# Four tables of tile 0 by one-hot matmuls, zeros written early, the top layer ahead of tile 2: a change to a one-core recommendation kernel

## The chip, the cores and the metric

One core of a Trainium2 chip runs the whole program. The metric is device time in microseconds (us) of one execution; three timed runs of the kernel before gave 463.9 us as their median (463.83 to 467.54). Five engines work side by side: TensorE (PE, its weight loads shown as PEld), VectorE (DVE), ScalarE (ACT), GpSimd (POOL) and SyncE (SP). Each works its own instructions off in order and waits for others by semaphores.

## The reference

A batch of 2048 rows has 26 ids each. Each id looks up a row of 32 floats in its own table; a two-layer cross network (CIN) multiplies the fields pairwise, and a three-layer top network follows.

```python
e = jnp.stack([tbl_0[ids[:, 0]], ..., tbl_25[ids[:, 25]]], axis=1)   # [2048, 26, 32]

def _cin_layer(x_prev, x0, W, b):
    return jnp.einsum('bik,bjk,hij->bhk', x_prev, x0, W) + b[None, :, None]
x1 = _cin_layer(e, e, W1, b1)          # 128 maps
x2 = _cin_layer(x1, e, W2, b2)         # 128 maps
z = jnp.sum(jnp.concatenate([x1, x2], axis=1), axis=-1)              # [2048, 256]
h = jnp.concatenate([z, dense_ctx], axis=1)
h = jnp.maximum(h @ W_top1 + b_top1, 0.0)
h = jnp.maximum(h @ W_top2 + b_top2, 0.0)
y = h @ W_top3                                                       # [2048, 1]
```

All in float32. Tables have 1000 to 125000 rows.

## The kernel before, in words

The batch is cut into 16 tiles of 128 rows (`TILES`), two to a block g; tile t = 2g + u uses buffer u of everything that is doubled: `E[u]` (gathered rows), `Q[u]` (operands and products; `Q[1]` lies in the tensor `shared`), `BD[u]` (the block-diagonal operand, L248), `ids_sb[u]`. Since x1 is never needed by itself, the kernel folds both CIN layers into weights `V` of 31 slabs once, at the start (V1 products L566, their copies L827 and L423, turned sums L604 and L607, scaled by `scale_quad`). Each tile then runs through these stages.

- **POOL** (L529) gathers one field of 128 rows with each indirect DMA (L538), in three groups of fields (`ARRIVAL`: 10 to 17, 18 to 25, 0 to 9). It knows only its own queue and the wait that `E[u]` is free. Six small tables (`LOOKUP`: fields 1, 5, 2, 3, 4, 7) are not gathered but looked up: DVE compares ids with row numbers to a one-hot matrix (`lookup_columns`, L1013), and PE multiplies it with the table, split in three bf16 parts (`lookup`, L646). For tile 0 this holds for the two fields of `FIRST` = (1, 5) alone (`lookup_first`, L651; its compare is L1170); the other four are gathered, so POOL issues 24 gathers for tile 0 and 20 for every later tile.
- **DVE** turns each group (`group_turned`, L1053), copies fields to PSUM (L1060) and forms products (`group_products`): the 64 cross products of the first and second group (L1064) and the pairs within these groups (nine instructions, L1070, their second operand read from PSUM) both after the second group has landed; then it reduces the looked-up rows (L1032, L1037), turns the third group, and forms that group's pairs (six instructions, L1070, both operands in SBUF). After them comes the one-hot compare for the next tile.
- **ACT** copies each turned group into `BD[u]` (`fill_blockdiag`, L891, four instructions a group). The zeros around the blocks are written once: for `BD[0]` by ACT (L824), for `BD[1]` by DVE (L1189). The tables of the lookup lie in `BD[1]` (`table_f32`) until they have been split by `round_parts` (L816) and `less_part` (L1007).
- **PE** runs four octets a tile, each of sixteen half-matmuls of rows 0 (L618) and sixteen of rows 1 (L632), then the lookup for the next tile, then the z sums with `V` (`z_sums`, L674, 62 rows). ACT copies each octet's sums out (L860 to L877) and z (`copy_z`, L898). The top network of block g - 1 is interleaved with the octets of block g: `top1` (L692 to L694, four chunks) in the even tile, `top2` (L702) in the odd one.
- **SP** loads weights and ids, moves the gram sums (L494, L498) and stores.

The order on each engine is written out by hand. PE, for instance, in the loop over blocks:

```python
        def even_tile(g):
            t = 2 * g
            octet(g, 0, t, 0)
            top1(g - 1, t, BOTH, bass.ds(BLK * (g - 1), BLK), (0, 1))
            octet(g, 0, t, 1)
            top1(g - 1, t, BOTH, bass.ds(BLK * (g - 1), BLK), (2, 3))
            octet(g, 0, t, 2)
            octet(g, 0, t, 3)
            lookup(t + 1, (s_h1c, M1 * g))
            z_sums(t, 0)
```

PE starts a tile when the fills are done (`s_q0`), which ACT does after DVE has turned the third group.

## Time and profile before

| | us |
|---|---|
| median of three timed runs | 463.9 |
| the profiled execution, its own time | 461.97 |
| its span in the trace | 460.1 |
| PE busy / weight loads | 445.2 / 426.7 |
| DVE / ACT / POOL busy | 329.8 / 330.2 / 315.4 |

The span runs from the first to the last instruction; 1.9 us of the execution lie around it. Times in rows are us from the span's start. "x16" after a group is the number of records in it; an fp32 matmul makes two records, so eight matmuls are x16. The bracket at a row's end is idle time before it and what ended it.

### The profile page before, as it was taken

The page shows a single profiled execution, that of the slowest core. Times are in us where ns is not written, and L with a number is a line of the kernel's source. Part 1 is how long each engine was busy: PE and PEld are TensorE (multiplying, and loading weights), DVE is VectorE, ACT ScalarE, POOL GpSimd, SP SyncE. Part 2 cuts the span into 40 slices and gives each one's busy share as a digit, 9 for nine tenths or more (in the row PEclk, how much of TensorE's full clock was granted, in tenths as well). Part 3 has the DMA queues.
Part 4 walks back from the last instruction along what each step waited for, and adds up shares of the span by engine and source line. Part 5 has one row for each costly group of instructions (what it writes and reads, how often), then busy time and mean ns, then how long its engine had stood idle before and what let it go on. Part 6 is the DMA issues. An engine that isn't in the chain of part 4 may idle for free.

```text
span 460.1 us, 11693 instructions
## 1 busy us (share of the span) xinstructions
PE 445.2 (97%) x4494; PEld 426.7 (93%) x4494; DVE 329.8 (72%) x512; ACT 330.2 (72%) x922; POOL 315.4 (69%) x328
## 2 busy tenths in 40 slices
PE   4999987999999999999999999999999999999997
PEld 4879987999999999999999999999999999999996
DVE  6569999694959497785959495967869495948000
ACT  4679755968776776778686777778676867677652
POOL 5787777777777777777777777777777777772000
PEclk9999997999999999999999999999999999999999
DMA  9552020111202020201111020202020110100000
GB/s 209 148 160 39 15 56 13 34 38 23 49 17 55 13 54 13 54 13 45 23 21 47 15 53 13 54 13 55 13 54 13 20 48 16 17 14 14 1 9 0
DMA packets 27305, 17.96 MB, mean 39 GB/s; under 512 B 11482, under 2 KB 24977, under 8 KB 27281
## 3 DMA queue, kind: packets, MB, share of 16 engines
q1 hardware_dynamic: 14688, 12.10, 9.2%
q0 software_dynamic: 10368, 5.33, 7.5%
q10 hardware_dynamic: 2224, 0.21, 0.4%
q8 instruction: 14, 0.23, 0.2%
q14 instruction: 11, 0.08, 0.1%
HBM read 15.81 MB, written 0.01 MB: 34 GB/s over the span
## 4 chain that ended last, share of the span: by engine, by line
PE 87%; DVE 8%; ACT 3%; issue 1%; DMA 1%; DVEq 0%; ACTq 0%
PE bank L632 24%; PE bank L674 23%; PE bank L618 15%; PE bank L646 7%; PE bank L702 6%; PE bank L692 3%; PE bank L693 3%; PE bank L566 2%; DVE one_hot_sb L1013 2%; ACT sums_sb L827 1%; DVE products_sb L1070 1%; PE bank L563 1%; DVE blockdiag_sb L1007 1%; PE bank L710 1%; PE bank L694 1%
## 5 line engine op out<-in xcount | busy, mean ns | idle before, releaser
L538 POOL DMA_INDIRECT embedding_sb<-tbl,idx_all_sb x324 | 315.2, 973 | 102.0 <-issue 98.4
L1013 DVE TENSOR_TENSOR one_hot_sb<-lookup_ids_sb,bank 125x2048 bf16<-125x2048 int32 (+1 forms) x30 | 115.2, 3881 | 0.0
L674 PE MATMUL bank<-sums_sb,shared_sb 128*128 128x128 f32 x992 | 114.6, 276 | 0.0
L674 PEld LDWEIGHTS bank<-sums_sb,shared_sb 128*128 128x128 f32 x992 | 112.0, 192 | 2.6 <-issue 2.6
L877 ACT ACTIVATE sums_sb<-bank 128x432 f32<-128x432 f32 x128 | 68.0, 531 | 41.4 <-PE bank L632 40.3
L869 ACT ACTIVATE sums_sb<-bank 32x96 f32<-32x96 f32 (+1 forms) x256 | 64.8, 253 | 3.0
L632 PE MATMUL bank<-blockdiag_sb,shared_sb 128*128 128x108 f32 x512 | 65.8, 283 | 0.0
L632 PE MATMUL bank<-blockdiag_sb,products_sb 128*128 128x108 f32 x512 | 64.5, 279 | 0.0
L632 PEld LDWEIGHTS bank<-blockdiag_sb,shared_sb 128*128 128x128 f32 x512 | 61.2, 196 | 0.0
L632 PEld LDWEIGHTS bank<-blockdiag_sb,products_sb 128*128 128x128 f32 x512 | 59.7, 192 | 0.0
L891 ACT ACTIVATE blockdiag_sb<-shared_sb 32x256 f32<-32x256 f32 (+1 forms) x96 | 43.6, 454 | 18.1 <-DVE shared_sb L1053 17.0
L891 ACT ACTIVATE blockdiag_sb<-products_sb 32x256 f32<-32x256 f32 (+1 forms) x96 | 43.6, 454 | 15.1 <-DVE products_sb L1053 13.9
L1053 DVE STREAM_TRANSPOSE shared_sb<-embedding_sb 128x256 f32<-128x256 f32 (+1 forms) x24 | 16.9, 706 | 43.3 <-DMA embedding_sb<-tbl,idx_all_sb 42.4
L618 PEld LDWEIGHTS bank<-blockdiag_sb,shared_sb 128*80 128x80 f32 x512 | 41.5, 155 | 6.9 <-issue 5.7
L618 PE MATMUL bank<-blockdiag_sb,shared_sb 128*80 128x44 f32 x512 | 42.2, 246 | 5.1 <-ACT blockdiag_sb L891 5.1
L860 ACT ACTIVATE gram_sb<-bank 16x320 f32<-16x320 f32 x64 | 27.4, 428 | 21.6 <-PE bank L618 21.1
L618 PEld LDWEIGHTS bank<-blockdiag_sb,products_sb 128*80 128x80 f32 x512 | 40.2, 152 | 2.4 <-issue 0.5
L618 PE MATMUL bank<-blockdiag_sb,products_sb 128*80 128x44 f32 x512 | 41.1, 243 | 0.4 <-ACT blockdiag_sb L891 0.4
L646 PE MATMUL bank<-table_parts_sb,one_hot_sb 125*128 125x96 bf16 x840 | 38.2, 206 | 0.0
L646 PEld LDWEIGHTS bank<-table_parts_sb,one_hot_sb 125*128 125x128 bf16 x840 | 37.6, 98 | 0.0
L1053 DVE STREAM_TRANSPOSE products_sb<-embedding_sb 128x256 f32<-128x256 f32 (+1 forms) x24 | 17.1, 712 | 27.5 <-DMA embedding_sb<-tbl,idx_all_sb 26.5
L702 PE MATMUL bank<-top_activations_sb,w_top_sb 128*128 128x256 f32 (+1 forms) x144 | 30.6, 358 | 0.5 <-ACT top_activations_sb L904 0.5
(111 smaller groups left out, 487.9 us busy)
## 6 DMA issues: line engine op xcount, KB each, us to landing
lookup_ids_sb<-ids_lookup SPq DMA_DIRECT2D x15, 384.0 KB, 3.5
embedding_sb<-tbl,idx_all_sb POOLq DMA_INDIRECT x324, 2.3
w_top_sb<-w_top_in SPq DMA_DIRECT2D x2, 512.0 KB
sums_sb<-gram_sb SPq DMA_DIRECT2D x64, 16.0 KB
sums_sb<-w2t SPq DMA_DIRECT2D x1, 640.0 KB, 9.8
blockdiag_sb<-tbl SPq DMA_DIRECT2D x4, 156.2 KB
sums_sb<-w2t SPq DMA_DIRECT2D x1, 512.0 KB, 8.4
sums_sb<-gram_sb SPq DMA_DIRECT2D x32, 8.0 KB
```

What stands on the lines that cost most here:

```text
L538: pool.indirect_dma_start(out=E[u][:, f * K:(f + 1) * K], out_offset=None, in_=tables[f], in_offset=bass.IndirectOffsetOnAxis(ap=idx_all[: ...
L618: mm = pe.matmul(bank[0:R0, T_BANK[r], b * Q4 * N0:(b + 1) * Q4 * N0], Q[u][:, 8 * o + b, 0:R0], BD[u][:, 8 * o + b, :, 0:N0], start=True, ...
L632: mm = pe.matmul(bank[0:R1, HALF_BANK[k], b * Q4 * N1:(b + 1) * Q4 * N1], Q[u][:, 8 * o + 4 * k + b, LO1:HI1], BD[u][:, 8 * o + 4 * k + b, ...
L646: mm = pe.matmul(looked_up[f], one_hot[:, c, :], table_parts[:, c].rearrange("p s k -> p (s k)"), start=(c == chunks_of(f)[0]), stop=(c == ...
L674: mm = pe.matmul(z, V[rows, s, :], T[rows, s, COLS[u]], start=n in (0, Z2_SLABS), stop=n in (Z2_SLABS - 1, NS - 1))
L702: mm = pe.matmul(bank[:, TOP_BANK[c], 0:cols.stop - cols.start], wt2_sb[:, k, c * P:(c + 1) * P], h1_sb[:, k, cols], start=(k == 0), stop= ...
L860: act.activation(GSo[XYR:R0, o], rows0(o)[XYR:R0, 1:N0], ACT.Copy).then_inc(s_gram, 1)
L869: ins = act.activation(To[q * QUAD:(q + 1) * QUAD, u, o, S_1 + 1 + j:S_1 + 1 + j + n], sums[h * SPLIT:(h + 1) * SPLIT, 1 + c:1 + c + n], A ...
L877: act.activation(T1o[0:R1, u, o, k], bank[0:R1, HALF_BANK[k], 0:4 * Q4 * N1].rearrange("p (b q j) -> p j q b", b=4, q=Q4), ACT.Copy).then_ ...
L891: ins = act.activation(BD[u][rows, :, q, 1 + lo:1 + hi], Q[u][rows, :, field_columns(lo, hi)], ACT.Copy)
L1013: dve.tensor_tensor(one_hot[:, c:c + m * n, :].rearrange("p (f c) b -> p f c b", f=m), ids_sb[u][0:LR, i:i + m, :].unsqueeze(2).broadcast_ ...
L1053: dve.transpose(Q[u][:, :, field_columns(lo, hi)].rearrange("p b i -> p i b"), E[u][:, lo * K:hi * K].rearrange("p (i k) -> p i k", k=K)). ...
```

## The change

Eight parts. `FIRST` becomes (1, 5, 2, 3): four tables of tile 0 are looked up, and POOL gathers 20 + 2 fields. The one-hot matrix for the 1000-row tables lies in the gram buffer, that for the 1250-row ones in its own. The zeros of `BD[1]` are written in two halves: the part in which no table lies (`ZERO_B` = 17 of 32 onwards) by DVE before it waits for w1, the rest by ACT after the fills of tile 0. The pairs within groups 1 and 2 are formed per group (`group_runs`), from tile 1 on. `V` is stored in the order in which it is scaled, so DVE scales quads 6 and 7 with one instruction each. Eight matmuls of zeros open PE's program. Chunks 0, 1 and 2 of `top1` of block 0 stand ahead of tile 2 instead of between its octets, on PE and on ACT. Block 1 is written out ahead of the loop, which starts at 2.

```diff
-FIRST = (1, 5)
+FIRST = (1, 5, 2, 3)
...
+        def group_runs(lo):
+            out = []
+            for c, l, m, dims in RUNS:
+                (n, cs, sl, sm), *rest = dims
+                both = l >= X and (n - 1) * sl >= Y - X
+                if both and (lo == X or lo == Y):
+                    i = 0 if lo == X else n // 2
+                    out.append((c + i * cs, l + i * sl, m + i * sm, ((n // 2, cs, sl, sm), *rest)))
+                elif not both and (C, X, Y)[(l >= X) + (l >= Y)] == lo:
+                    out.append((c, l, m, dims))
+            return out
...
-            sp.wait_ge(s_hot0, 1)
+            sp.wait_ge(s_hot0, len(SIZES))
...
+            pe.wait_ge(s_warm[0], 1)
+            for i in range(8):
+                mm = pe.matmul(bank[:, 7, 0:P], own[:, 8, :], own[:, 8, :], start=True, stop=True)
+            mm.then_inc(s_warm[1], 1)
...
             z_sums(1, 1)
-            with pe.Fori(1, BLOCKS - 1) as g:
+            top1(0, 2, BOTH, slice(0, BLK), (0,))
+            pe.wait_ge(s_lrow, 2)
+            top1(0, 2, BOTH, slice(0, BLK), (1, 2))
+            even_tile(1, ((3,), ()))
+            odd_tile(1)
+            with pe.Fori(2, BLOCKS - 1) as g:
...
             fill_blockdiag(0, 0, first=True)
+            act.wait_ge(s_cast, 6)
+            act.wait_ge(s_rest, 4)
+            act.memzero(BD[1][:, 0:ZERO_B]).then_inc(s_zero, 1)
...
-            fill_blockdiag(1, 0)
+            fill_blockdiag(1, 0, groups=range(2))
             copy_z(1, 1)
-            with act.Fori(1, BLOCKS - 1) as g:
+            copy_h1(0, BOTH, (0,))
+            fill_blockdiag(1, 0, groups=(2,))
+            copy_h1(0, BOTH, (1, 2))
+            even_tile(1, ((3,), ()))
+            odd_tile(1)
+            with act.Fori(2, BLOCKS - 1) as g:
...
-                for c, l, m, dims in RUNS if n else ():
-                    if (l < X) == (n == 2):
+                if n == 0 and split:
+                    dve.wait_ge(s_field, 2 * (2 * g + u) + 1)
+                for c, l, m, dims in group_runs(lo) if split else RUNS if n else ():
+                    if split or (l < X) == (n == 2):
...
+            dve.memset(own[:, 8, :], 0.0).then_inc(s_warm[0], 1)
...
-            dve.memset(own[:], 0.0).then_inc(s_zeroed, 1)
+            dve.memset(own[:, 0:8, :], 0.0).then_inc(s_zeroed, 1)
+            dve.memset(BD[1][:, ZERO_B:K], 0.0).then_inc(s_half, 1)
...
+            for i, size in enumerate(SIZES):
+                m, n, r = len(FIRST_OF[size]), size // LR, ROW0[size]
+                at = FIRST.index(FIRST_OF[size][0])
+                dve.tensor_tensor(one_hot0[i].rearrange("p (f c) b -> p f c b", f=m),
+                                  ids_sb[0][0:LR, at:at + m, :].unsqueeze(2).broadcast_to([LR, m, n, P]),
+                                  row_bank[:, r:r + n].unsqueeze(1).unsqueeze(3).broadcast_to([LR, m, n, P]),
+                                  ALU.is_equal).then_inc(s_hot0, 1)
...
-            dve.wait_ge(s_cast, 6)
-            dve.memset(BD[1][:], 0.0).then_inc(s_zero, 1)
+            dve.wait_ge(s_half, 1)
             set_ones(1)
```

On DVE, the operands of tile 1 from the turning of group 1 (`Q[1]` is `shared_sb`, the fields in PSUM are `bank`). Before:

```order
L1053 STREAM_TRANSPOSE shared_sb<-embedding1_sb 128x8x32 [waits embeddings_gathered1_0,half_rows1_ready1]
L1060 COPY bank<-shared_sb 128x32x8 [waits embeddings_transposed1]
L1053 STREAM_TRANSPOSE shared_sb<-embedding1_sb 128x8x32 [waits embeddings_gathered1_1]
L1060 COPY bank<-shared_sb 128x32x8 [waits embeddings_transposed1]
L1064 TENSOR_TENSOR shared_sb<-shared_sb,bank 128x32x64 [waits fields_in_psum]
L1070 TENSOR_TENSOR shared_sb<-shared_sb,bank 128x32x6
```

Now (lines are those of the changed kernel):

```order
L1103 STREAM_TRANSPOSE shared_sb<-embedding1_sb 128x8x32 [waits embeddings_gathered1_0,half_rows1_ready1]
L1110 COPY bank<-shared_sb 128x32x8 [waits embeddings_transposed1]
L1122 TENSOR_TENSOR shared_sb<-shared_sb,bank 128x32x3 [waits fields_in_psum]
L1122 TENSOR_TENSOR shared_sb<-shared_sb,bank 128x32
L1122 TENSOR_TENSOR shared_sb<-shared_sb,bank 128x32x2x2 x2
L1122 TENSOR_TENSOR shared_sb<-shared_sb,bank 128x32x4x4
L1122 TENSOR_TENSOR shared_sb<-shared_sb,bank 128x32x4
L1122 TENSOR_TENSOR shared_sb<-shared_sb,bank 128x32
L1122 TENSOR_TENSOR shared_sb<-shared_sb,bank 128x32x3
L1103 STREAM_TRANSPOSE shared_sb<-embedding1_sb 128x8x32 [waits embeddings_gathered1_1]
```

Eight products of group 1 have moved ahead of the wait for the gathers of group 2; eight more follow L1114 in place of the nine.

On ACT, between the octets of tile 1 and those of tile 2, from the fill of group 1 (`BD[0]` is `blockdiag0_sb`, z and h1 lie in `top_activations_sb`). Before, in front of the loop:

```order
L891 ACTIVATE blockdiag0_sb<-products0_sb 32x32x8 [waits embeddings_transposed0]
L891 ACTIVATE blockdiag0_sb<-products0_sb 32x32x8 x3
L891 ACTIVATE blockdiag0_sb<-products0_sb 32x32x10 [waits embeddings_transposed0]
L891 ACTIVATE blockdiag0_sb<-products0_sb 32x32x10 x3
L898 ACTIVATE top_activations_sb<-bank,cin_bias_k_sb 128x128 [waits z_ready]
L898 ACTIVATE top_activations_sb<-bank,cin_bias_k_sb 128x128
```

Now:

```order
L930 ACTIVATE blockdiag0_sb<-products0_sb 32x32x8 x3
L938 ACTIVATE top_activations_sb<-bank,cin_bias_k_sb 128x128 [waits z_ready]
L938 ACTIVATE top_activations_sb<-bank,cin_bias_k_sb 128x128
L944 ACTIVATE top_activations_sb<-bank,b_top1_sb 128x256 [waits h1_ready]
L930 ACTIVATE blockdiag0_sb<-products0_sb 32x32x10 [waits embeddings_transposed0,half_rows1_ready0]
L930 ACTIVATE blockdiag0_sb<-products0_sb 32x32x10 x3
L944 ACTIVATE top_activations_sb<-bank,b_top1_sb 128x256 [waits h1_ready] x2
```

The fill of the third group has moved behind the z copy and the copy of chunk 0, and the copies of chunks 1 and 2 stand behind it.

## Rows read from the trace of the kernel before

**Rows 1.** PE's timeline around tile 1: start us, us, engine, group, [idle before]
```profile
60.13 7.15 PE L674 MATMUL bank<-sums_sb,shared_sb 128*128 128x128 f32 x62
72.37 2.33 PE L618 MATMUL bank<-blockdiag_sb,shared_sb 128*80 128x44 f32 x16 [5.09 <-ACT blockdiag_sb L891]
...
77.72 1.28 PE L618 MATMUL bank<-blockdiag_sb,shared_sb 128*80 128x44 f32 x16
...
80.68 1.28 PE L618 MATMUL bank<-blockdiag_sb,shared_sb 128*80 128x44 f32 x16
...
95.96 1.28 PE L618 MATMUL bank<-blockdiag_sb,products_sb 128*80 128x44 f32 x16
```

**Rows 2.** Busy time in one us: stretch, length, five engines, PEclk, DMA share, GB/s
```profile
70.00:71.00 1.00, 0.00 (x0) 0.00 (x0) 0.96 (x5) 0.86 (x2) 0.91 (x1) 0.78 0.10 16
```

**Rows 3.** Timelines of PE and ACT ahead of tile 3 and of tile 15
```profile
114.10 7.15 PE L674 MATMUL bank<-sums_sb,shared_sb 128*128 128x128 f32 x62
...
118.73 1.99 ACT L891 ACTIVATE blockdiag_sb<-shared_sb 32x320 f32<-32x320 f32 x4 [1.29 <-DVE shared_sb L1053]
...
417.30 7.15 PE L674 MATMUL bank<-sums_sb,shared_sb 128*128 128x128 f32 x62
...
422.23 2.00 ACT L891 ACTIVATE blockdiag_sb<-shared_sb 32x320 f32<-32x320 f32 x4 [1.60 <-DVE shared_sb L1053]
```

**Rows 4.** DVE's timeline for tile 3, and where it begins for tile 15
```profile
110.61 0.68 DVE L1053 STREAM_TRANSPOSE shared_sb<-embedding_sb 128x256 f32<-128x256 f32 x1 [6.12 <-DMA embedding_sb<-tbl,idx_all_sb]
...
113.98 3.17 DVE L1070 TENSOR_TENSOR shared_sb<-shared_sb,bank 128x192 f32<-128x192 f32 x9
...
118.73 2.35 DVE L1070 TENSOR_TENSOR shared_sb<-shared_sb 128x320 f32<-128x320 f32 x6
...
414.01 0.67 DVE L1053 STREAM_TRANSPOSE shared_sb<-embedding_sb 128x256 f32<-128x256 f32 x1 [5.97 <-DMA embedding_sb<-tbl,idx_all_sb]
```

**Rows 5.** POOL's timeline: one gather at the start, one in tile 3
```profile
29.83 2.39 POOL L538 DMA_INDIRECT embedding_sb<-tbl,idx_all_sb  x1 [0.30 <-issue]
...
118.19 0.94 POOL L538 DMA_INDIRECT embedding_sb<-tbl,idx_all_sb  x1 [0.30 <-issue]
```

**Rows 6.** DVE's groups by shape up to 70 us: busy us, mean ns
```profile
L1070 DVE TENSOR_TENSOR shared_sb<-shared_sb,bank 128x512 f32<-128x512 f32 x2 | 1.3, 684 | 0.0
L1070 DVE TENSOR_TENSOR shared_sb<-shared_sb,bank 128x256 f32<-128x256 f32 x3 | 1.2, 417 | 0.0
```

**Rows 7.** DVE's timeline in the start
```profile
4.23 1.48 DVE L1108 TENSOR_TENSOR w_sym_sb<-gram_sb 128x676 f32<-128x676 f32 x1 [1.67 <-DMA gram_sb<-w]
...
24.26 2.27 DVE L1170 TENSOR_TENSOR first_one_hot_sb<-lookup_ids_sb,bank 125x2048 bf16<-125x2048 int32 x1
28.98 0.49 DVE L1007 TENSOR_TENSOR top_activations_sb<-top_activations_sb 128x320 f32<-128x320 f32 x1 [2.45 <-ACT table_parts_sb L816]
29.39 2.02 DVE L1007 TENSOR_TENSOR blockdiag_sb<-blockdiag_sb,table_parts_sb 125x1792 f32<-125x1792 f32 x1
...
46.87 1.90 DVE L1147 TENSOR_SCALAR shared_sb<-bank,scale_sb 128x128 f32<-128x128 f32 x7
...
57.38 2.94 DVE L1189 MEMSET blockdiag_sb<- 128x3456 f32 x1 [0.67 <-issue]
```

**Rows 8.** PE's timeline: third and fourth slab of the V1 products
```profile
8.17 1.06 PE L566 MATMUL bank<-w_sym_sb,sums_sb 128*128 128x208 f32 x2
...
9.26 0.55 PE L566 MATMUL bank<-w_sym_sb,sums_sb 128*128 128x208 f32 x2
```

**Rows 9.** The loads of w2 from 1.5 to 2.2 us: first and last start; KB, us to landing
```profile
L450 SPq DMA_DIRECT2D sums_sb<-w2t x2: 426/451/476, 1.2 to 1.7; - x2
...
sums_sb<-w2t SPq DMA_DIRECT2D x1, 384.0 KB, 6.4
```

**Rows 10.** ACT's timeline: the first copy after the fills of tile 0
```profile
47.22 0.43 ACT L860 ACTIVATE gram_sb<-bank 16x320 f32<-16x320 f32 x1 [1.60 <-PE bank L618]
```

**Rows 11.** PE's timeline: the top layer after the last z copy
```profile
452.19 0.46 PE L692 MATMUL bank<-top_activations_sb,w_top_sb 128*128 128x128 f32 x2 [0.28 <-ACT top_activations_sb L898]
```

More of the change, by code:

```diff
@@ L126 @@
 assert 2 * XYR == P and (X - NG) * NF <= P
+QUADS_OF = [list(range(S_1 + 1 + j, S_1 + 5 + j)) for j in (X + 4, Y + 4, X, Y, C, C + 4)]
+QUADS_OF += [[S_1 + 9, S_1 + 10, S_XYC, S_XYC + 1], [S_1, S_XY, S_G]]
+V_ORDER = sum(QUADS_OF, [])
+V_AT = {s: i for i, s in enumerate(V_ORDER)}
 OWN_XY, REST_XY = (Y - X) * F, (F - Y) * X
@@ L167 @@
 RUN = (1, 2, 3, 4, 5)
-FIRST = (1, 5)
-assert tuple(LOOKUP)[:2] == FIRST and set(FIRST) < set(RUN) and len({LOOKUP[f] for f in FIRST}) == 1
+FIRST = (1, 5, 2, 3)
+assert tuple(LOOKUP)[:len(FIRST)] == FIRST and set(FIRST) < set(RUN)
 assert all(C <= f < X for f in LOOKUP) and set(RUN) < set(LOOKUP)
@@ L263, in dlrm_program @@
         own = sb("own_weights", [P, 9, P])
-        one_hot0 = sb("first_one_hot", [LR, chunks_of(FIRST[-1])[-1] + 1, P], BF16)
+        FIRST_OF = {rows: [f for f in FIRST if LOOKUP[f] == rows] for rows in SIZES}
+        CH0 = len(FIRST_OF[SIZES[0]]) * SIZES[0] // LR
+        CH1 = len(FIRST_OF[SIZES[1]]) * SIZES[1] // LR
+        one_hot0 = [GS[0:LR].rearrange("p x b -> p (x b)").bitcast(BF16)[:, 0:CH0 * P].rearrange("p (c b) -> p c b", b=P),
+                    sb("first_one_hot", [LR, CH1, P], BF16)[:]]
         scale_sb = sb("scale", [P, NS])
@@ L359, in dlrm_program @@
         SLABS += [*range(S_XYC, S_G), S_1, S_XY, S_G]
-        QUADS_OF = [list(range(S_1 + 1 + j, S_1 + 5 + j)) for j in (X + 4, Y + 4, X, Y, C, C + 4)]
-        QUADS_OF += [[S_1 + 9, S_1 + 10, S_XYC, S_XYC + 1], [S_1, S_XY, S_G]]
-        assert sorted(sum(QUADS_OF, [])) == sorted(SLABS) == list(range(NS))
+        assert sorted(V_ORDER) == sorted(SLABS) == list(range(NS))
         Z2_SLABS = NS - 3
@@ L673, in z_sums @@
                     rows = slice(0, P if s <= S_G else R1)
-                    mm = pe.matmul(z, V[rows, s, :], T[rows, s, COLS[u]], start=n in (0, Z2_SLABS),
+                    mm = pe.matmul(z, V[rows, V_AT[s], :], T[rows, s, COLS[u]], start=n in (0, Z2_SLABS),
                                    stop=n in (Z2_SLABS - 1, NS - 1))
@@ L880, in copy_rows1, with fill_blockdiag @@
                                        ACT.Copy).then_inc(s_e1[k], 1)
-            def fill_blockdiag(g, u, first=False):
+            def fill_blockdiag(g, u, first=False, groups=range(3)):
                 act.wait_ge(s_p1[u], HALVES * g + FREE)
@@ L886, in fill_blockdiag @@
                     act.wait_ge(s_one, u + 1)
-                for n, (lo, hi) in enumerate(ARRIVAL):
+                for n in groups:
+                    lo, hi = ARRIVAL[n]
                     act.wait_ge(s_et[u], 3 * g + n + 1 + FREE)
@@ L1076, in group_products, with group_operands @@
                     ins.then_inc(s_q1[u], 1)
-            def group_operands(g, u, n, first=False):
+            def group_operands(g, u, n, first=False, split=True):
                 group_turned(g, u, n, first)
-                group_products(g, u, n)
+                group_products(g, u, n, split)
             def weight_h2(e, cols):
```

68 lines of the change are left out of this document (34 added, 34 removed).

## The prediction

> **What bounds the kernel now.** I read four views in this order. The page's busy shares first: PE is busy for 445.2 of 460.1 us, so PE sets the time, except where it stands idle. The chain of waits and PE's timeline then show where that is: 5.8 us at the start, 5.09 us ahead of tile 1, and small gaps in the last 9 us. The reader is to see in [rows 1] that the gap ahead of tile 1 ends with ACT's fill of the block-diagonal operand (`BD[1]`), and that it is followed by a slow octet: the octet that starts at 72.37 takes 5.35 us to the next one, which takes 2.96. In the gap the granted clock fell from full to half (2.4 to 1.2 GHz), between 70 and 71, with PE idle since 67.3 [rows 2]; the first octet ran at half, which cost 5.35 - 2.96 = 2.4 us.
>
> The third view is what stands behind PE in the later tiles, and it decides this forecast. PE never idles visibly after tile 1, but something else is just as fast. At tile 3 ACT ends the last fill at 118.73 + 1.99 = 120.72 and PE starts the tile at about 121.09 (its z sums end, as modelled, at 121.25, the next matmul 0.16 earlier): a slack of 0.37. At tile 15 it is 424.23 against 424.29: a slack of 0.06 [rows 3]. The fourth view tells who is behind ACT: in every tile DVE idles some 6 or 4 us until the gathers of the second group of fields have landed, and then works without a pause to the fill: 110.61 to 118.73, 8.12 us [rows 4]. Those landings go from 110.61 to 414.01 in twelve tiles, 25.28 us each. That is POOL's pace: a gather takes 0.94 us and 0.30 to the next [rows 5], so twenty take 24.9 and, with some stretched ones, 25.28. POOL waits for nothing; so its queue (24 gathers for tile 0, 20 for each later one, x324) is a second clock of the kernel, and PE runs 0.06 to 0.4 us behind it. Whatever the start gains, PE can't be earlier than this queue allows.
>
> **The change, part by part: the gather queue.** Fields 2 and 3 of tile 0 are no longer gathered: x324 becomes x322, 2 x 1.24 = 2.5 us from the tile-0 gathers on. Own pairs early: DVE's nine products over the second-group chain become eight for the first group, issued in the idle time before the second group lands, and eight after it. The nine take 3.17 us [rows 4] for 72 columns of 32, 2304 elements a partition. From 128x512 at 684 ns and 128x256 at 417 ns [rows 6] an element costs 1.04 ns, so 2.40 us are elements and 0.77 / 9 = 0.086 is each instruction's own. Half is 1.20 + 8 x 0.086 = 1.89; the chain is shorter by 1.28. The bounds are 1.59 (a plain half) and nothing. The extra 0.6 us per tile of DVE lies in the idle 6 us. On this the Trainium skill, VectorE: DVE Perf Modes, on the TRN2 errata, speaks against the split: an fp32 tensor_tensor takes (N + 151) / 0.96 ns. By it the eight would be 2.46 us, the chain only 0.7 shorter and the gain 3.2 instead of 3.8; but nine would then take 3.81, and the trace has 3.17, since back-to-back instructions overlap. So the supply of each tile comes 2.5 + 1.28 = 3.8 us earlier, if gathers are stretched as before.
>
> They are stretched by DVE: the gather at 29.83 took 2.39 instead of 0.94 under DVE's subtraction of two SBUF tensors (29.39 to 31.41) [rows 5, 7]. Products that read their second operand from PSUM (113.98 to 117.15) did this to none. The split products are of that kind, and the C products, which stretch a gather by about 0.3 us per tile, move by 1.28 against a gather period of 1.24, so they meet the queue where they did. I take no change; the ends are 1 us either way.
>
> **The start.** Eight zero matmuls go ahead of the first real one. The first slabs ran cold: two matmuls of 208 columns take 1.06 us at 8.17 and 0.55 at 9.26 [rows 8]. A warm clock for all three looks worth 1.8 us (0.6 a slab), but the third slab needs w2's second part: issued at 1.7, landed 6.4 later, at 8.1 [rows 9]. So two slabs run fast and then wait; only the third is really quicker: 0.5 us, between 0 and 0.6.
>
> The one-hot compare for fields 2 and 3 is 2560 elements where 2048 take 2.27 [rows 7]: 2.8 us on DVE, into 2.45 us of idle ahead of `less_part`. Net with the 0.5: the chain is 0.15 us earlier there. PE gets 20 more lookup matmuls; they fall before its idle time ahead of tile 1 and cost nothing while that gap stands. Queued behind the later one-hot semaphore on SP are the load of tile 2's ids, the top weights and the dense parts, needed 25 us later. The reductions cost 0.15. Seven scalings (1.90) become two products of 512 and 384: 1.15 by [rows 6], -0.75. The zero fill of `BD[1]` (2.94 and 0.67 of idle ahead of it) goes from DVE: -3.6. Its halves are paid elsewhere: 1620 of 3456 elements, 1.4 us, on DVE in the 1.67 us for which it waits for w1 [rows 7], and the other half, at about that price, on ACT in the 1.60 us of idle after the fills of tile 0 [rows 10], so at most 0.1 late. Both groups of own pairs lie in tile 1's chain: +0.6. Sum for the start of tile 1: -0.15 + 0.15 - 0.75 - 3.6 + 0.6 = -3.75, so 68.6. PE's z sums end at 67.3, so the gap shrinks from 5.09 to some 1.2 us, over before the point of the old gap at which the clock fell, and the cold octet's 2.4 us go too. PE ends tile 1 about 6.1 us earlier, at 89.9.
>
> **Top layer ahead of tile 2.** The three chunks (0, 1, 2) are not new work, but they add two waits. Chunk 0 needs the z copy: the same handover in the tail leaves about 0.8 us from z sums ending 451.4 to PE at 452.19 [rows 11]. ACT has chunk 0's copy in front of the last group's fill, which is two microseconds long, and PE's two chunks cover only part of it: another 0.8. So 6.1 becomes 4.5 at tile 2. The fill of the last group waits behind both copies on ACT, and PE's tile 2 waits for that fill.
>
> **Sum.** PE's own path would gain 4.5. The gather path gains 3.8, and its slack of 0.06 at the last tile adds next to nothing. The smaller of the two decides: 3.8. Against the profiled execution, 461.97 - 3.8 = 458.2 us. The median of the three timed runs is 463.9, 1.9 above that execution; the same gain off it gives 460.1. A measurement tells about 1%, 4.6 us, from no change here, so this is just inside it.
>
> **Rivals.**
> PE's path decides and is better: fewer gathers are stretched at the start, where the queue lost 1.45 us at 29.83 alone, so supply leads by 5, and the two waits at tile 2 overlap more than I think. For: the copies of the start move against the gathers. Against: the same DVE work is still there. Gain 5.2, 458.7.
>
> The clock falls after all: the gap ahead of tile 1 and the waits at tile 2 add up. For: the new gaps are three where there was one. Against: each is a fraction of the 5.09, with matmuls between them. It costs the 2.4 us of a cold octet: PE's path gains 2.1, which then decides: 461.8. A warm-up whose clock is lost again in the wait for w2's second part is hidden by the 5 us elsewhere, up to a microsecond.
>
> Nothing is gained: stretched gathers. If the C products meet a gather 0.3 us worse each tile, 13 tiles give 3.8 back: 463.9. Against: the shift is one period.
>
> Slower: the same mechanism, with DVE's added instructions stretching gathers too. Its place is the gather queue, and it decides from 0.3 us more per tile; with two more stretches of 0.35 in each of 13 tiles it costs 9.1, less 3.8: 5.3 slower, 469.2. For: 29.83 shows that a stretch can be 1.45. Against: no gather under a product with a PSUM operand was stretched. The Trainium skill, SBUF — State Buffer, on the shared port pair, has a DVE instruction with two SBUF inputs contend only with a GpSimd instruction that reads SBUF; with at most one it does not contend. By that rule this rival is out; the rows of this tile agree.
>
> **How the numbers follow.** Forecast (queue decides, gain 3.8): 0.53, with its own range 459.3 to 462. PE's path, better: 0.23. Clock falls: 0.10. Nothing gained: 0.10. Slower: 0.04. The range takes in the first and the third, most of the second and the near side of the fourth, and is cut where 2 in 10 are left out: 457.5 to 463.0. Faster by over 1% is a gain over 4.6: the second case's 0.23 less its lower end, plus the upper end of the forecast: 0.31. Slower by over 1%: most of 0.04 (0.03). The rest, 0.66, is within 1%.
>
> **What would show it.** Right: POOL with 322 gathers and landings of each tile's second group 2.5 us earlier (tile 3 near 108.1, tile 15 near 411.5); DVE from landing to the last fill in 6.8 instead of 8.1; tile 1 starting on PE near 68.6 after about 1.2 idle, at full clock; the third slab still at 8.1 to 8.2; PE waits of under 1 us each ahead of chunk 0 and of tile 2's first octet; and from tile 3 on ACT's last fill ending within 0.1 us of PE's start. Wrong: visible slack between fill and PE in the last tiles (then the gain is PE's), a gather pace other than 25.28, a half clock anywhere after 10 us.

## The result, and the profile of the kernel after

The changed kernel takes 460.15 us in the median (459.65 to 461.88, 8 runs), the kernel before 463.85 (462.88 to 467.54, 8 runs beside it): ratio 0.9927, 95% interval 0.9906 to 0.9947. The forecast was 460.1 in a range of 457.5 to 463.0. The two profiled executions lie closer: 461.97 before (span 460.1) and 460.00 after (span 458.2). Why the first of them was a short one comes out of an experiment below.

The page of the kernel after, groups of instructions (busy us, mean ns | idle before):

```profile
L563 POOL DMA_INDIRECT embedding_sb<-tbl,idx_all_sb x322 | 314.8, 978 | 101.5 <-issue 97.8
```

Two gathers are gone, but the mean of one grew from 973 to 978 ns: 314.8 us for 322, where 324 took 315.2 before.

TensorE's timeline of the kernel after (start us, us, engine, group, [idle before]), the start and the turn to tiles 1 and 2, which answer to [rows 1, 8]:

```profile
1.26 3.78 PE L581 MATMUL bank<-own_weights_sb 128*128 128x128 f32 x16 [1.26 <-DVE own_weights_sb L1152]
5.96 0.62 PE L597 MATMUL bank<-w_sym_sb,sums_sb 128*128 128x208 f32 x2 [0.92 <-DVE w_sym_sb L1162]
...
8.01 0.67 PE L597 MATMUL bank<-w_sym_sb,sums_sb 128*128 128x208 f32 x2 [0.67 <-DMA sums_sb<-w2t]
...
8.81 0.98 PE L597 MATMUL bank<-w_sym_sb,sums_sb 128*128 128x208 f32 x2
...
17.78 4.59 PE L594 MATMUL bank<-w_sym_sb,sums_sb 128*128 128x260 f32 x20
...
61.81 7.15 PE L705 MATMUL bank<-sums_sb,shared_sb 128*128 128x128 f32 x62
70.19 1.31 PE L649 MATMUL bank<-blockdiag_sb,shared_sb 128*80 128x44 f32 x16 [1.23 <-ACT blockdiag_sb L930]
...
73.18 1.28 PE L649 MATMUL bank<-blockdiag_sb,shared_sb 128*80 128x44 f32 x16
...
84.43 7.15 PE L705 MATMUL bank<-sums_sb,shared_sb 128*128 128x128 f32 x62
92.39 0.67 PE L723 MATMUL bank<-top_activations_sb,w_top_sb 128*128 128x256 f32 x2 [0.81 <-ACT top_activations_sb L938]
...
96.04 1.34 PE L649 MATMUL bank<-blockdiag_sb,products_sb 128*80 128x44 f32 x16 [0.49 <-ACT blockdiag_sb L930]
```

The reader is to see four things. The zero matmuls (1.26) warm the clock: the first slab (two matmuls of 208 columns) takes 0.62, where it took 1.06 cold. After the wait of 0.67 us for w2 the slabs are slow again (0.98), and the block of 20 begins at 17.78; the windows below show the clock. Tile 1 begins at 70.19 after 1.23 idle (5.09 before), and at full clock: its first octet takes 2.99. Tile 2 follows after two waits of 0.81 and 0.49.

Busy time by windows of 1 us in the start of the kernel after (stretch, length, TensorE busy, then the granted clock as a share of 2.4 GHz, DMA share, GB/s):

```profile
7.00:8.00 1.00, 0.33 (x3) 1.00 1.19 281
8.00:9.00 1.00, 0.99 (x5) 0.72 1.20 289
9.00:10.00 1.00, 1.00 (x6) 0.50 1.20 291
10.00:11.00 1.00, 1.00 (x5) 0.50 1.20 281
11.00:12.00 1.00, 1.00 (x6) 0.57 1.46 205
12.00:13.00 1.00, 1.00 (x9) 1.00 0.99 118
```

VectorE's timeline of the kernel after, for tile 3, for tile 15 and for one tile between, which answers to [rows 4]:

```profile
109.08 0.68 DVE L1103 STREAM_TRANSPOSE shared_sb<-embedding_sb 128x256 f32<-128x256 f32 x1 [4.87 <-DMA embedding_sb<-tbl,idx_all_sb]
...
112.47 1.85 DVE L1122 TENSOR_TENSOR shared_sb<-shared_sb,bank 128x96 f32<-128x96 f32 x8
...
115.90 2.35 DVE L1122 TENSOR_TENSOR shared_sb<-shared_sb 128x320 f32<-128x320 f32 x6
...
161.05 0.67 DVE L1103 STREAM_TRANSPOSE shared_sb<-embedding_sb 128x256 f32<-128x256 f32 x1 [6.91 <-issue]
...
413.23 0.69 DVE L1103 STREAM_TRANSPOSE shared_sb<-embedding_sb 128x256 f32<-128x256 f32 x1 [5.42 <-DMA embedding_sb<-tbl,idx_all_sb]
```

From landing to the last fill it is 6.82 us (115.90 - 109.08; 8.12 before, 6.84 forecast), and the eight products take 1.85 (1.89 forecast). By the Trainium skill, VectorE: DVE Perf Modes, on the TRN2 errata, an estimate for eight would have been 2.46; the rows decide against that for products that follow each other. The landings are 25.35 us apart ((413.23 - 109.08) / 12), as before, but only 1.53 (tile 3) and 0.78 (tile 15) earlier than in [rows 4], not 2.5. The one for tile 5 is late beyond the pace (161.05, where two periods behind 109.08 give 159.78), and TensorE shows it. The queue was not late there. This is the last gather that this landing needs:

```profile
157.22 0.94 POOL L563 DMA_INDIRECT embedding_sb<-tbl,idx_all_sb  x1 [0.31 <-issue]
```

It ends at 158.16, and 2.89 us pass until VectorE goes on; in tiles 2 to 4 and 7 to 15 of this execution it is 1.34 to 1.58, and in the kernel before 1.50 at tile 5. So TensorE's wait of 1.08 belongs to this one landing, not to the pace of the queue:

```profile
170.00 1.34 PE L649 MATMUL bank<-blockdiag_sb,shared_sb 128*80 128x44 f32 x16 [1.08 <-ACT blockdiag_sb L930]
```

At tile 3 the fill ends at 115.90 + 2.01 = 117.91 and TensorE starts at about 118.29, a slack of 0.38. Later the slack is larger; at tile 8, for instance, ScalarE and TensorE have:

```profile
242.85 1.99 ACT L930 ACTIVATE blockdiag_sb<-products_sb 32x320 f32<-32x320 f32 x4 [1.30 <-DVE products_sb L1103]
```

```profile
245.86 1.28 PE L649 MATMUL bank<-blockdiag_sb,products_sb 128*80 128x44 f32 x16
```

That is 1.02 us; at tile 15 it is still 0.23 (422.17 to 422.40). So in this execution TensorE's own path set the time from tile 3 on, except at tile 5.

### The profile page after: what moved, and what is told of

Same layout as the page of the kernel before. It is cut to its first block, busy times and chain, and to the rows that moved or that the text cites. A ratio compares the mean times of both kernels' runs of the same rounds, so it can differ in the third digit from the quotient of the medians.

```text
span 458.2 us, 11826 instructions
## 1 busy us (share of the span) xinstructions
PE 447.9 (98%) x4530; PEld 428.6 (94%) x4530; DVE 338.4 (74%) x614; ACT 331.8 (72%) x923; POOL 315.0 (69%) x326
## 4 chain that ended last, share of the span: by engine, by line
PE 62%; POOL 26%; issue 9%; DVE 1%; DMA 1%; ACT 1%; ACTq 0%; DVEq 0%; POOLq 0%
POOL embedding_sb L563 26%; PE bank L663 18%; PE bank L705 17%; PE bank L649 11%; PE bank L733 5%; PE bank L677 5%; PE bank L723 2%; PE bank L724 2%; DMA idx_all_sb<-ids 1%; PE bank L741 1%; PE bank L725 1%; DMA embedding_sb<-tbl,idx_all_sb 1%; DVE shared_sb L1114 0%; DVE shared_sb L1122 0%; DVE shared_sb L1103 0%
## 5 line engine op out<-in xcount | busy, mean ns | idle before, releaser
L563 POOL DMA_INDIRECT embedding_sb<-tbl,idx_all_sb x322 | 314.8, 978 | 101.5 <-issue 97.8
L663 PE MATMUL bank<-blockdiag_sb,shared_sb 128*128 128x108 f32 x512 | 64.5, 279 | 0.0
L663 PEld LDWEIGHTS bank<-blockdiag_sb,shared_sb 128*128 128x128 f32 x512 | 59.7, 192 | 0.0
L649 PE MATMUL bank<-blockdiag_sb,shared_sb 128*80 128x44 f32 x512 | 41.1, 243 | 2.3 <-ACT blockdiag_sb L930 2.3
```

The source lines that it names most:

```text
L563: pool.indirect_dma_start(out=E[u][:, f * K:(f + 1) * K], out_offset=None, in_=tables[f], in_offset=bass.IndirectOffsetOnAxis(ap=idx_all[: ...
L649: mm = pe.matmul(bank[0:R0, T_BANK[r], b * Q4 * N0:(b + 1) * Q4 * N0], Q[u][:, 8 * o + b, 0:R0], BD[u][:, 8 * o + b, :, 0:N0], start=True, ...
L663: mm = pe.matmul(bank[0:R1, HALF_BANK[k], b * Q4 * N1:(b + 1) * Q4 * N1], Q[u][:, 8 * o + 4 * k + b, LO1:HI1], BD[u][:, 8 * o + 4 * k + b, ...
```

## The experiments

All spans and positions are of the profiled execution of each kernel, all medians of its timed runs, all ratios against the kernel before beside it.

**The kernel before again.** Nothing is edited.

> The kernel before, again, for its typical time and a second profile of it. Both theories expect 463.9 us as the median. They part in the profile. Theory Q (the queue of gathers decides in the tiles): the last gather and the landing for tile 15 move with the span from one execution to the next, and ScalarE's copies into the block-diagonal operand of tiles 3 to 15 end within 0.1 us of TensorE's need. Theory P (TensorE's own path decides): the landings have slack to spare and the start of tile 1 (77.72) alone moves with the span.

462.8 us (462.23 to 467.18, 12 runs; the kernel before in its own runs there 463.6); ratio 0.9992 (0.9968 to 1.0015). So two sets of runs of one code differ by 0.8 us, and differences below that are not told apart here. The profiled execution is 463.32 us. Its timelines of GpSimd and VectorE:

```profile
21.60 3.00 POOL L538 DMA_INDIRECT embedding_sb<-tbl,idx_all_sb  x1 [0.31 <-issue]
...
418.02 0.94 POOL L538 DMA_INDIRECT embedding_sb<-tbl,idx_all_sb  x1 [0.30 <-issue]
```

```profile
22.08 1.30 DVE L392 COPY one_hot_sb<-shared_sb 128x260 f32<-128x260 f32 x6 [1.02 <-ACT shared_sb L827]
23.20 1.28 DVE L392 COPY sums_sb<-shared_sb 128x260 f32<-128x260 f32 x6
```

In the first profile the gather under these copies took 2.06 us, the first gather was 0.35 earlier and the last one began at 416.75. Here it is 418.02, 1.27 later, and the span is 1.4 longer. TensorE waited 0.75 us more at tile 2; the start of tile 1 had moved by 0.25 only (72.62). So in this pair the queue's position goes with the time, as theory Q has it, and it acts at tile 2. Its other sign is there in part: the slack between fill and TensorE is 0.15 to 0.68 in tiles 3 to 12 and within 0.1 only in tiles 13 to 15. The 461.97 us of the profile on which the sum was made were an execution with an early queue.

**Zero matmuls away.**

```diff
-            pe.wait_ge(s_warm[0], 1)
-            for i in range(8):
-                mm = pe.matmul(bank[:, 7, 0:P], own[:, 8, :], own[:, 8, :], start=True, stop=True)
-            mm.then_inc(s_warm[1], 1)
...
-            dve.wait_ge(s_warm[1], 1)
```

> The changed kernel without the eight zero matmuls and the wait of VectorE for them; nothing that the output needs is left out. Theory Q: the queue of gathers starts as early as before and nothing of it depends on the start of TensorE, so the time stays at 460.1 us (within 0.3). Theory P: the zero matmuls hold VectorE's first copies back, which began at 18.53 us after and 17.48 before; without them the first tile starts 1.0 to 1.5 us earlier, tile 1 too, and the time is 458.7 to 459.1 us.

459.33 us (459.09 to 464.62, 9 runs); ratio 0.9935 (0.9903 to 0.9968). The median is 0.8 lower, at the edge of what is told apart and between the two theories (459.8 to 460.4, 458.7 to 459.1). If it is a gain, the profile gives it another reason than theory P did. The block of 20 begins at 18.27, tile 1 at 70.72, 0.5 later than in the profile after, and yet the span is 0.8 shorter. What is earlier is the queue:

```profile
23.98 2.06 POOL L563 DMA_INDIRECT embedding_sb<-tbl,idx_all_sb  x1 [0.30 <-issue]
```

The same gather took 2.90 after. Over its first 46 gathers the queue had 4.96 us above 0.94 each, against 5.71 after; its last gather began at 414.09 instead of 415.87. So 0.75 of these 1.8 us come from the start; most of the rest, 1.06, lies in gathers behind the 46th, and why they were stretched less stays open. TensorE waits for no landing from tile 3 to the last.

**Own pairs late again.**

```diff
-            def group_operands(g, u, n, first=False, split=True):
+            def group_operands(g, u, n, first=False, split=False):
```

> The changed kernel with its own pairs multiplied behind the landing again, in all tiles, so that the chain of nine instructions (8.12 us where eight make 6.84) is back. Theory Q: plus 1.28 us whole, 461.4 us. Theory P: the landings have 0.35 us to spare against TensorE, so plus 0.9 us in the tiles at most, less what the shorter VectorE work of tile 1 gives back; 460.6 to 461.0 us.

461.43 us (11 of 12 runs from 460.36 to 462.88, one of 504.39; 0.9955, 0.9937 to 0.9973). That is 1.28 over the kernel after and 1.08 over its repeat below: what theory Q had (461.4), though the 461.0 at the end of theory P's range is nearer than 0.8. TensorE waits 0.80 us at tile 3 and 0.37 at tile 6 for ScalarE's fill.

**Two tables looked up instead of four.**

```diff
-FIRST = (1, 5, 2, 3)
+FIRST = (1, 5)
```

> The changed kernel with two tables of tile 0 looked up by one-hot matmuls instead of four (the rows of the other two are gathered again, two gathers more in the queue; the second group of one-hot operands is not built). Theory Q: two gathers of 1.26 us more, all of it at the end: 462.6 us, and the landing for tile 3 about 2.5 us later than 115.9. Theory P: only what exceeds the slack of 0.35 us: at most 462.2 us, and less (460.5) if the landings are set by something else than the count of gathers ahead of them, as the landing for tile 3 came only 1.5 us earlier where 2.5 us were taken out.

462.96 us (461.75 to 463.55, 12 runs; 0.9985, 0.9968 to 1.0003), plus 2.8: the gain is gone. The last gather begins at 418.76, 2.9 after the 415.87. Here the clock of the start was kept through a wait of the same length, so the start was the earliest of all, and it did not help:

```profile
8.04 0.62 PE L597 MATMUL bank<-w_sym_sb,sums_sb 128*128 128x208 f32 x2 [0.72 <-DMA sums_sb<-w2t]
...
8.68 0.56 PE L597 MATMUL bank<-w_sym_sb,sums_sb 128*128 128x208 f32 x2
```

```profile
16.16 4.59 PE L594 MATMUL bank<-w_sym_sb,sums_sb 128*128 128x260 f32 x20
```

```profile
71.57 2.34 PE L649 MATMUL bank<-blockdiag_sb,shared_sb 128*80 128x44 f32 x16 [4.93 <-ACT blockdiag_sb L930]
```

TensorE was ready for tile 1 at 59.49 + 7.15 = 66.6, but the old gap with its cold octet was back. VectorE, relieved of the same zeros, idled for the landing of tile 1, where in the kernel after it came without idling at 61.13:

```profile
62.53 0.67 DVE L1103 STREAM_TRANSPOSE shared_sb<-embedding_sb 128x256 f32<-128x256 f32 x1 [3.63 <-DMA embedding_sb<-tbl,idx_all_sb]
```

So the two gathers fewer, and not only what VectorE is spared, close that gap.

**One gather a tile fewer, before and after.** The same edit in both kernels, with VectorE's count of landed gathers adjusted; the rows of field 25 are left out from tile 2 on.

```diff
                     for f in (f for f in range(lo, hi) if f not in FIRST) if every else gathered(lo, hi):
+                        if f == 25 and t >= 2:
+                            continue
```

> The kernel before with 19 gathers a tile instead of 20 from tile 2 on. The rows of field 25 are not fetched there, so those tiles compute with the rows of an earlier one; nothing else is left out. The queue of gathers then gains 1.25 us with each tile and stops to decide, and the time is TensorE's own path with the start as it was. Theory Q (the queue decides in the kernel before; its typical run, 463.6 us, is 1.6 over the profiled 461.97 because the queue stood 1.5 us later in it): 461.5 to 462.0 us, the gap of 5.1 us before tile 1 unchanged. Theory P (TensorE's own path decides already): 463.4 to 463.6 us, no gain.

> The changed kernel with the same cut (field 25 not fetched from tile 2 on). Theory Q: the two chains are about level after the change, and what the queue adds is the landings that come late in single tiles (1.08 us at tile 5 in the profiled run): 458.9 to 459.2 us, and from k5_before19 to here the gain of TensorE's path alone, 2.5 to 2.9 us. Theory P: 460.1 us, no gain, and from k5_before19 to here the whole 3.5 us.

Before: 462.98 us (461.87 to 464.52; 0.9990, 0.9977 to 1.0004). After: 459.37 us (458.01 to 461.9, 6 runs; 0.9911, 0.9883 to 0.9940). TensorE waits for no landing after tile 2 in either profile, so these are the times of its own path. In the kernel before it is level with the queue: without the queue the time is 0.6 us lower, within what is told apart, where theory Q had 1.6 to 2.1 and theory P nothing. The medians give TensorE's path a gain of 3.6 us, the shortest runs (461.87, 458.01) 3.9; I expected 2.5 to 2.9 here, and the forecast had 4.5. In the kernel after the queue and its landings may still add something: 0.8 in the median, 1.6 between the shortest runs. The path itself varies with the start. The profiled execution of the second kernel (461.06) has:

```profile
8.66 1.06 PE L599 MATMUL bank<-w_sym_sb,sums_sb 128*128 128x208 f32 x2 [1.32 <-DMA sums_sb<-w2t]
...
14.34 0.92 PE L599 MATMUL bank<-w_sym_sb,sums_sb 128*128 128x208 f32 x2
```

A wait of 1.32 us, and slabs at half clock until about 15.2; the block of 20 begins at 19.87, 2.1 us later than in the kernel after.

**The early zeros alone**, in the kernel before.

```diff
+            act.wait_ge(s_cast, 6)
+            act.wait_ge(s_rest, 4)
+            act.memzero(BD[1][:, 0:ZERO_B]).then_inc(s_zero, 1)
...
             dve.memset(own[:], 0.0).then_inc(s_zeroed, 1)
+            dve.memset(BD[1][:, ZERO_B:K], 0.0).then_inc(s_half, 1)
...
-            dve.wait_ge(s_cast, 6)
-            dve.memset(BD[1][:], 0.0).then_inc(s_zero, 1)
+            dve.wait_ge(s_half, 1)
```

> The kernel before with one part of the change alone: the second block-diagonal operand is zeroed early, one half by VectorE ahead of the weights and one by ScalarE after tile 0's fill. Theory Q: the queue of gathers is as long as before, VectorE is 3.6 us earlier in the first tiles but waits for the same landings: 463.2 to 463.6 us. Theory P: the 5.1 us of waiting before tile 1 shrink to 1.5 to 2.5 us: 460.5 to 461 us.

463.6 us (462.33 to 465.61, 12 runs; 1.0012, 0.9994 to 1.0029): nothing gained. Five of the runs took 465.1 to 465.6, over 0.8 more than any of the kernel before beside it; no profile caught one. TensorE's timeline shows what became of it:

```profile
70.80 1.60 PE L620 MATMUL bank<-blockdiag_sb,shared_sb 128*80 128x44 f32 x16 [2.99 <-ACT blockdiag_sb L893]
```

```profile
96.00 1.34 PE L620 MATMUL bank<-blockdiag_sb,products_sb 128*80 128x44 f32 x16 [2.20 <-ACT blockdiag_sb L893]
```

The gap ahead of tile 1 shrank by 2.1 us, and a gap of 2.20 opened ahead of tile 2, where there had been none (95.96 before, 96.00 now). VectorE's saving was given back one tile later: it idles 6.18 us until the second group of tile 2 has landed, at 85.74. So in the kernel before the queue stands right behind TensorE's path: a saving on that path alone is given back at the next tile. With the cut above (0.6 us) it means that the two are level, not that the queue alone set the time.

**The top layer's products not ahead of tile 2**, with and without the zero matmuls.

```diff
-            top1(0, 2, BOTH, slice(0, BLK), (0,))
-            pe.wait_ge(s_lrow, 2)
-            top1(0, 2, BOTH, slice(0, BLK), (1, 2))
-            even_tile(1, ((3,), ()))
+            even_tile(1)
```

> The changed kernel with the top layer's first products behind tile 2's first octets again, as before, and the fill of tile 2's operand in one piece. TensorE then waits for that fill with nothing to do, about 4.3 us instead of 1.3, and has the 3.2 us of the top layer still ahead of it. Theory Q with the forecast's sizes (TensorE's path had 0.7 us in hand over the queue): plus 2.3 us, 462.4 us. Theory P (no slack at all): plus 3.0 us, 463.1 us. If the fill is the later one only by what the queue makes it, and the gap is smaller than 4.3 us, the gain of this part is smaller than I forecast.

> The changed kernel without the zero matmuls and without the top layer ahead of tile 2; nothing is left out. Theory Q (the two chains are level, and neither part brings anything that the other chain does not hold back): 459.3 to 459.8 us, as without the zero matmuls alone. Theory P (TensorE's path decides and the top layer ahead gains what I forecast): 459.3 plus 2.3 to 3.0, 461.6 to 462.3 us.

460.48 us (0.9944, 0.9925 to 0.9962) with the zero matmuls, 459.15 us (458.27 to 459.84, 5 runs; 0.9909, 0.9893 to 0.9926) without. Both theories expected more for the first, 2.3 and 3.0; it costs 0.3, within the noise. The second has the lowest median of the study, but it is not told apart from the 459.33 without the zero matmuls alone. Its timelines of ScalarE and TensorE at tile 2:

```profile
89.21 1.99 ACT L923 ACTIVATE blockdiag_sb<-products_sb 32x320 f32<-32x320 f32 x4 [1.59 <-DVE products_sb L1093]
91.47 0.62 ACT L931 ACTIVATE top_activations_sb<-bank,cin_bias_k_sb 128x128 f32<-128x128 f32 x2 [0.27 <-PE bank L701]
```

```profile
84.28 7.15 PE L701 MATMUL bank<-sums_sb,shared_sb 128*128 128x128 f32 x62
91.27 1.33 PE L645 MATMUL bank<-blockdiag_sb,products_sb 128*80 128x44 f32 x16
```

Nothing is idle there: the last fill ends at 91.20, before TensorE's z sums do. In the kernel after, ScalarE has two copies for the top layer in front of that fill, and it ends at 94.01 + 1.98. So with a queue that is early enough the top layer ahead adds the two waits (0.81 and 0.49) to an order that had none. Where the landing is late it covers some of it. In the kernel after VectorE has the last part at 90.52 and the fill could run from 91.34 to 93.35; tile 2 and 3.16 us of top layer behind it would be level with a start at 96.5, where it was 96.04. So it gains an estimated 0.5 there by these rows. On the whole it is worth nothing that can be measured.

**TensorE kept busy in the wait for w2.**

```diff
             for i, j in enumerate(V1_ORDER):
+                if i == 2:
+                    pe.wait_ge(s_half, 1)
+                    for _ in range(6):
+                        pe.matmul(bank[0:108, 7, 0:108], BD[1][:, 20, :], BD[1][:, 20, :], start=True, stop=True)
```

> The changed kernel with six more zero matmuls (they read VectorE's early zeros) ahead of the first product that needs the second part of w2, so that TensorE is not idle while it waits for that load; nothing is left out. Where the wait was 0.67 to 1.44 us in the profiles so far, the 20 products of one form behind it began at 16.16 (level kept), 17.78, 19.87 and 19.84 us (level lost for some time). Theory C (the loss comes from that idle wait): the products' clock stays at the upper level in every execution, the 20 begin at 16.1 to 16.8 us, the first tile 1.0 to 1.6 us earlier than in the changed kernel; the time gains 0 to 0.5 us in the median, since the queue of gathers then decides, and its spread shrinks. Theory D (the level is given and taken whatever TensorE does there): the stretch at half clock shows up as before, the time stays 460.1 us or is 0.3 longer.

461.17 us (460.11 to 463.71, 9 runs; 0.9954, 0.9934 to 0.9975): 1.0 over the kernel after, where theory C had a gain of up to 0.5 and theory D at most 0.3 more. In the profile (463.36) the start came as theory C has it: full clock in all windows, the block of 20 at 16.83. One profile can't tell it from the one above that kept its clock without help. The time did not follow: at tile 3 the fill was the later one, and there the clock fell:

```profile
119.63 1.90 PE L653 MATMUL bank<-blockdiag_sb,shared_sb 128*80 128x44 f32 x16 [2.12 <-ACT blockdiag_sb L934]
121.33 3.73 PE L667 MATMUL bank<-blockdiag_sb,shared_sb 128*128 128x108 f32 x16
124.85 2.99 PE L737 MATMUL bank<-top_activations_sb,w_top_sb 128*128 128x256 f32 x8
```

```profile
122.00:123.00 1.00, 1.00 (x7) 0.50 0.12 17
```

These groups take 1.34, 2.01 and 1.91 at full clock: 3.4 us lost behind a wait of 2.12. Part of the wait is a late landing again. The last gather that it needed and VectorE's taking over are:

```profile
107.15 0.94 POOL L563 DMA_INDIRECT embedding_sb<-tbl,idx_all_sb  x1 [0.30 <-issue]
```

```profile
110.78 0.67 DVE L1107 STREAM_TRANSPOSE shared_sb<-embedding_sb 128x256 f32<-128x256 f32 x1 [5.46 <-DMA embedding_sb<-tbl,idx_all_sb]
```

It is 2.69 us from the gather's end (108.09), where the kernel after has 1.44 at this tile. So of the 2.12 some 1.25 are the landing and the rest is an early TensorE ahead of the queue; an earlier start made it wait longer, and then it paid twice. Three of the nine runs took 463.4 to 463.7, the other six 460.1 to 462.0; only one of the three was profiled, so that all three paid like this is not shown.

**The gathers moved by a small fill on GpSimd.**

```diff
+            pool.memset(pool_pad[:], 0.0)
             gather(0, 0, every=True)
```

> The changed kernel with one small zero fill on GpSimd (128 x 296) ahead of its first gather, which moves every gather by the length of that fill, some 0.2 to 0.5 us. In the profiles so far the gather under VectorE's copies of the first products took 2.06 us or 2.90 to 3.00, by where it stood against them. Theory S (what is added to the queue there depends on that phase): the sum of the stretches in the first 42 gathers, 5.5 us after, changes by 0.5 us or more either way, and the landings move by another amount than the shift. Theory R (each of those instructions adds its own amount): all landings and the time are later by the shift alone, 460.3 to 460.6 us.

460.34 us (459.82 to 462.42, 7 runs; 0.9928, 0.9914 to 0.9943), as without it. The fill took 0.34, the first gather then 2.39 instead of 1.08, and the later stretched ones 2.23, 2.96, 2.60 and 1.63, as in the repeat below (2.16, 2.93, 2.63, 1.63). The profiled execution (462.42) was the longest of its seven. What the fill moved and what the longer first gather did are not separated here, so nothing is decided between S and R.

**The kernel after again.**

> The changed kernel again, on this chip, for its typical time beside the others and a second profile. All theories: 460.1 us. If the start decides how long it takes, the begin of the first tile's products moves with the clock in the wait for w2 (16.2 to 19.9 us for the block of 20), and the time less than that, since the landings hold the later tiles.

460.35 us (459.4 to 462.29, 6 runs; 0.9936, 0.9916 to 0.9956). In this profile the zero matmuls did not warm the first slabs (1.06 and 0.98 us each until 10.25), the block of 20 began at 17.18, 0.6 earlier than in the first one, and this time TensorE had to wait at tile 3, for a landing 1.40 us behind its gather, so for the queue itself:

```profile
119.27 1.34 PE L649 MATMUL bank<-blockdiag_sb,shared_sb 128*80 128x44 f32 x16 [1.43 <-ACT blockdiag_sb L930]
```

From tile 4 on there is slack again (0.15 to 0.76). The chain of waits followed back from the end is 56% GpSimd and 24% TensorE here and 26% and 62% in the first profile, a division that hangs on slacks as small as 0.15. The two spans are 458.4 and 458.2.

## Why the prediction was right, and where it was not

**The total** came out, and the part of the reason that says that nothing is gained beyond the queue is shown: with the queue's two gathers back the gain is gone, and with the early zeros alone there is none. The two terms were measured one by one, each no closer than some 0.8 us. Own pairs early: 1.28 forecast, 1.28 measured. Two gathers fewer: 2.5 forecast, 2.8 measured, of which a part may be the cold octet that came back. Together 4.1 against 3.8, and 3.7 between the medians.

The other part, that the queue's gain is clearly the smaller one, did not hold. With a gather a tile fewer the kernel before gains only 0.6, so the queue's shortening alone could not have brought 3.7; TensorE's path had to become shorter by as much, and it did, by 3.6 to 3.9. Both chains gained about the same, and the agreement within 0.1 us is in part luck: of the two gains in the sum, one was forecast 0.3 too small and the other 0.6 to 0.9 too large. The sign that was to tell them apart points the other way. The prediction wanted ScalarE's last fill within 0.1 us of TensorE's start from tile 3 on, and named visible slack in the last tiles as the sign that the gain is TensorE's; the profile after has 0.23 to 1.02 us in all of these tiles but tile 5.

**The positions.** Between the two profiled executions the gain is only 2.0. The landings were forecast at 108.1 and 411.5 and came at 109.08 and 413.23. The term that failed is "as before" for the stretched gathers: over the first 46 they had 5.71 us above 0.94 each, 4.86 in the profile before and 6.00 in the second profile of before; over the whole queue it is 11.55, 10.12 and 10.91. The rows of one execution were taken for typical. That the gain off the median held nevertheless fits the timed runs of the kernel before, which lie near its later queue (463.3) and not near the earlier one (462.0); with two profiles this is a reading, not shown.

**Queue against TensorE.** I had TensorE's path ahead of the queue by 0.7 after the change. The cut kernels give it a gain of 3.6 to 3.9, not 4.5. It is level with the queue, and where the two meet changes from one execution to the next: in one profile 0.38 us of slack at tile 3, in the other a wait of 1.43.

**The start.** I took 0.5 us for the zero matmuls; in the profile after, VectorE's copies of the first products began at 18.53 instead of 17.48, 1.05 later and not 0.5 earlier. The bound "0 to 0.6" left out that the clock can fall again in the wait for w2's second part and stay at half for the next slabs (the prediction had that only as a remark in a rival). In the eight profiles with zero matmuls the block of 20 began at 16.16, 16.83, 17.18, 17.24, 17.74, 17.78, 19.84 and 19.87; in the six without at 16.73, 17.04, 17.26, 17.62, 18.05 and 18.27. The ranges overlap: no gain of 0.5 is seen, and a loss is shown for single executions only.

**Zero fill, one-hot, scalings.** The instructions came out as sized: the second one-hot 2.81 (2.8), the two scalings 1.15 (1.15), the fill's half 1.41 on VectorE; only the half on ScalarE took 1.73 where 1.4 was taken. The gap ahead of tile 1 is 1.23 (some 1.2) and at full clock, but both of its ends are 1.6 us later than forecast: TensorE's z sums end at 68.96 and tile 1 starts at 70.19 instead of 67.3 and 68.6. Of this some 1.2 is the start. Another 0.40 is a step that the prediction put at nothing: TensorE's 20 more matmuls for the lookup of tile 0, for which VectorE waits:

```profile
43.84 0.62 DVE L1094 TENSOR_REDUCE embedding_sb<-bank 128x96 f32<-128x288 f32 x2 [0.40 <-PE bank L688]
```

That these steps bring nothing while the queue stays as long was implied by the sum, and the zeros alone showed it; beside the shorter queue they were needed.

**Top layer ahead.** The first wait was priced right (0.8; 0.81), the second 0.3 too high (0.8; 0.49), but I took them as what is left of a wait. With an early queue the other order has none.

**The rivals.** "The clock falls" did not happen ahead of tile 1, but it did at tile 3 of one experiment. "Nothing gained" and "slower" needed a slower pace; it is 25.35 against 25.28, so 0.8 us over twelve tiles were given back, not 3.8. "PE's path decides" is what the first profile shows from tile 3 on, though not with a gain of 5.2; the second shows the queue's wait at tile 3 and TensorE's path behind it.

## What to carry to other kernels

Where two chains are level within half a microsecond, a saving on one can show up as a wait in the next stage (2.1 us did at tile 2); cut the other chain away for a moment (one gather a tile fewer) to read what each is worth. Take a second profile of the kernel before the sum is made: the position of the queue after the start differed by 1.3 us between two executions, more than most terms of the sum. And a warm-up ahead of a wait brought nothing here, and filling the wait did not either.

## What the runs showed of the hardware

**The copies hold a gather until they end.** In all 14 profiles one gather is held while VectorE's twelve copies (260 columns, fp32, SBUF to SBUF) run, and it ends 0.10 to 0.13 us behind the last of them. GpSimd and VectorE after:

```profile
22.44 2.90 POOL L563 DMA_INDIRECT embedding_sb<-tbl,idx_all_sb  x1 [0.30 <-issue]
...
30.64 2.61 POOL L563 DMA_INDIRECT embedding_sb<-tbl,idx_all_sb  x1 [0.30 <-issue]
```

```profile
23.95 1.27 DVE L404 COPY sums_sb<-shared_sb 128x260 f32<-128x260 f32 x6
...
30.41 2.02 DVE L1055 TENSOR_TENSOR blockdiag_sb<-blockdiag_sb,table_parts_sb 125x1792 f32<-125x1792 f32 x1
```

The gather ends at 25.34, the copies at 25.22. In four other profiles the pairs are 24.60 and 24.48, 24.73 and 24.63, 26.04 and 25.94, 25.40 and 25.28. Which gather is held depends on how long before the first copy (22.82 after) the gather under way had begun. Where it was 0.56 to 0.69 us (five profiles), that one ended after its normal 0.94 and the next was held, for 2.05 to 2.08; where it was 0.38 to 0.48 us (nine), it was held itself, for 2.90 to 3.00. This is 0.9 of the 1.3 us between the two profiles of the kernel before, and an argument for moving those copies off VectorE, which was not tried. The two profiles of the kernel after both have the longer form. The Trainium skill, SBUF — State Buffer, on the two separate sides, says that while VectorE runs an fp32 copy from SBUF to SBUF, GpSimd is locked out of the shared port and cannot write descriptors; further down, on the intuition of a bandwidth pool, it gives some 115 ns behind the copy's end. The traces agree, with 0.10 to 0.13 us. The subtraction of two SBUF tensors holds one too: 2.61 us, ending 0.82 after it.

**A landing can be late by itself.** From the end of the last gather of a group to VectorE's next instruction it is 1.30 to 1.62 us in tiles 2 to 15 of both profiles of the kernel before. In the changed kernels single landings took 2.0 to 3.1 us, for instance at tile 5 after (2.89) and at tile 3 with the filled wait (2.69), and in these two TensorE waited for it. What held them stays open.

**The clock at the start is not the kernel's alone.** The same waits of 0.67 and 0.72 us at 7.3 to 8.0 led to the lower level in one execution and not in the other; and in two with the same zero matmuls the first slab took 1.06 us. The clock column does not help there: it shows 1.00 from 5 us on in the kernel before too, where the slabs take 1.06 and 0.98 until 9.03, so ahead of its first fall the durations of the matmuls have to be read instead. What tells these executions apart stays open.
